# First gate and routing in one block, shared expert's weights stored in the layout of their use

### What does this kernel compute?

```python
def _L0_ffn_ref(hidden_states, gate_w, sgate_w, w13, w2, shared_gate_up_w, shared_down_w):
    ...
    shared = _silu_and_mul(x @ shared_gate_up_w.T) @ shared_down_w.T
    shared = shared * jax.nn.sigmoid(x @ sgate_w.T)
    router_logits = x @ gate_w.T
    routing_weights = jax.nn.softmax(router_logits.astype(jnp.float32), axis=-1)
    topk_w, topk_ids = jax.lax.top_k(routing_weights, TOP_K)
    def body(acc, ew):
        w13_e, w2_e, e = ew
        coef = jnp.sum(jnp.where(topk_ids == e, topk_w, 0.0), axis=-1)
        h = _silu_and_mul(x @ w13_e.T)
        return (acc + (h @ w2_e.T) * coef[:, None], None)
    ...
```

### Which lines change?

- `gate` for layer 0 and `routing` become one block, `gate_and_routing`. The routing's small tables load at the start. `G` has half the tiles, so ScalarE waits for GpSimd from tile 8 on. The routing's PSUM tiles are views of the gate's.
- The one-hot operands become float16 (`ohp`, `ohs`, `colh`). The tables that one partition computed (`scm`, `se`, `ws`) come from two small matmuls (`begun`, `sew`, `ptab`).
- The first stage splits 52 chunks of the 16 experts (1360 wide, the last 272) and 11 chunks of the shared expert (1536 wide, loaded in 2 to 4 pieces), which go to a tensor of their own, `w_sh`.
- Each shared chunk is then one load of both parts. Four are issued at the start of the block, the other seven between the stores of `xn`.
- `gate` for layer 1 keeps what it did there, in a function without the router.

```diff
 def ssm_first(nc, d, X, y_ssm):
-        NCH = NST // 2
+        CR = 1360
+        NRC = (E * WE + CR - 1) // CR
+        NCH = NRC + CSH
-        LAST = (1, 4, 6, 9, 11, 14, 16, 18, 20, 22, 24, 26, 28)
-        CW = NEX * WE // NCH
+        LAST = (1, 4, 6, 9, 11, 14, 16, 18, 20, 22, 24, 27)
...
+        def load_piece(eng, j):
+            w, k = d["w_all"], j % 2
+            if j < NRC:
+                eng.dma_start(wst[:, k, 0:width(j)], w[:, j * CR:j * CR + width(j)]).then_inc(w_in[k], 16)
+                return
+            up = wst[:, k, 0:HK * 2 * P].rearrange("p (k i) -> p k i", i=P)
+            for a, n, e, i in shared_pieces(j - NRC):
+                of = w[:, (E + e) * WE:(E + e + 1) * WE]
+                eng.dma_start(up[:, :, a:a + n], of[:, 0:HK * 2 * IE].rearrange("p (k i) -> p k i", i=IE)[:, :, i:i + n])\
+                   .then_inc(w_in[k], 16)
+                o = HK * 2 * IE + i // P * H
+                eng.dma_start(wst[a:a + n, k, HK * 2 * P:WC], of[i % P:i % P + n, o:o + H]).then_inc(w_in[k], 16)
+
+        def store_piece(eng, j):
+            k = j % 2
+            for z, part in enumerate((whi, wlo)):
+                to = (d["w_hi"], d["w_lo"])[z][:, j * CR:j * CR + width(j)] if j < NRC else d["w_sh"][:, shared_place(j - NRC), z, :]
+                eng.dma_start(to, part[:, k, 0:width(j)]).then_inc(w_out[k], 16)
...
+def gate_and_routing(nc, d, X, y_ssm, r):
-        G = m.sb("G", [P, TT, L])
+        G = m.sb("G", [P, TT // 2, L])
...
-        ohp = m.sb("ohp", [P, 4, P])
-        ohs = m.sb("ohs", [P, 4, NSTEP])
+        ohp = m.sb("ohp", [P, 4, P], F16)
+        ohs = m.sb("ohs", [P, 4, NSTEP], F16)
+        turn = m.sb("turn", [P, E])
+        begun = m.sb("begun", [P, 2, E])
+        sew = m.sb("sew", [P, 2])
+        colh = m.sb("colh", [P, P], F16)
+        flat = [t[:].rearrange("p k t -> p (k t)") for t in pt]
+        pr_, pc, pi, ptab = flat[0][:, 0:TT * E], flat[1][:, 0:TT * E], flat[2][:, 0:NSTEP], flat[3][0:1, :]
...
             @block.sync
             def _(sp):
+                sp.dma_start(ident[:], d["ident"]).then_inc(loaded, 16)
+                sp.dma_start(wr[:], d["w_router"].rearrange("(k p) n -> p k n", p=P)).then_inc(loaded, 16)
                 for dst, n in [(tri, "tri"), (ones, "ones"), (e_of, "e_of"), (thr, "thr"), (col, "col"), (tok, "tok")]:
-                    sp.dma_start(dst[:], d[n]).then_inc(loaded, 16)
-                sp.dma_start(turn[:], d["turn"]).then_inc(loaded, 16)
-                for c in range(CSH):
-                    for z, src in enumerate((d["w_hi"], d["w_lo"])):
...
+                    sp.dma_start(dst[:], d[n]).then_inc(r_loaded, 16)
+                sp.dma_start(turn[:], d["turn"].to_broadcast([P, E])).then_inc(r_loaded, 16)
+
+                def shared(c):
+                    to = 2 * shared_place(c) * WC
+                    sp.dma_start(r["Wreg"][:, to:to + 2 * WC], d["w_sh"][:, shared_place(c)].rearrange("p z n -> p (z n)"))\
+                      .then_inc(r["sw_in"][c], 16)
+
+                for c in range(4):
+                    shared(c)
+                for i in range(TT):
+                    sp.wait_ge(xn_rdy, i + 1)
+                    sp.dma_start(r["xn_d"][i * P:(i + 1) * P, :], xn[:, i % 4, :]).then_inc(xn_out[i % 4], 16)
+                    if i + 4 < CSH:
+                        shared(i + 4)
...
             @block.vector
-                dve.wait_ge(loaded, 112)
+                dve.wait_ge(r_loaded, 112)
+                own(V.tensor_copy(colh[:], col[:]))
+                dve.wait_ge(lg_out, 1)
...
+                V.tensor_copy(r["first"][:], start[0:1, :])
+                own(V.tensor_scalar(begun[:, 0, :], start[:], tok[:, 0:1], None, ALU.is_le))
+                own(V.tensor_tensor(begun[:, 1, :], begun[:, 0, :], turn[:], ALU.mult))
+                V.reduce_sum(sew[:], begun[:], AX.X).then_inc(se_rdy, 1)
                 for g in range(TT * TOPK):
...
-                    V.tensor_scalar(ohp[:, g % 4, :], col[:], pp[:, i, k:k + 1], None, ALU.is_equal)
-                    V.tensor_scalar(ohs[:, g % 4, :], col[:, 0:NSTEP], stf[:, i, k:k + 1], tok[:, i:i + 1],
+                    V.tensor_scalar(ohp[:, g % 4, :], colh[:], pp[:, i, k:k + 1], None, ALU.is_equal)
+                    V.tensor_scalar(ohs[:, g % 4, :], colh[:, 0:NSTEP], stf[:, i, k:k + 1], tok[:, i:i + 1],
                                     ALU.is_equal, ALU.mult).then_inc(oh_rdy, 1)
-                own(V.tensor_tensor(scm[:], start[0:1, :].unsqueeze(1).to_broadcast([1, NSTEP, E]),
-                                    col[0:1, 0:NSTEP].unsqueeze(2).to_broadcast([1, NSTEP, E]), ALU.is_le))
-                own(V.reduce_sum(se[:], scm[:], AX.X))
...
+                dve.wait_ge(tab_rdy, 1)
+                V.tensor_copy(r["tab"][0:1, :, :], ptab[:, 0:2 * NSTEP].rearrange("p (a n) -> p a n", a=2))
...
             @block.tensor
+                pe.wait_ge(se_rdy, 1)
+                for q in range(2):
+                    mm = nc.tensor.matmul(ptab[:, q * NSTEP:(q + 1) * NSTEP], sew[:, q:q + 1], ident[:, 0:NSTEP],
+                                          start=True, stop=True)
+                mm.then_inc(tab_rdy, 1)
...
 def experts_and_ssm(nc, d, r, X, y_ssm):
-                        pe.wait_ge(r["sw_in"][c], 64 * len(shared_pieces(c)))
+                        pe.wait_ge(r["sw_in"][c], 16)
```

More of the change, by code:

```diff
@@ L513, in ssm_first, with width, loads, in_count @@
         AHEAD = 2
-        def cut(w, j):
-            return w[:, j * CW:(j + 1) * CW]
+        def width(j):
+            return min(CR, E * WE - j * CR) if j < NRC else WC
+        def loads(j):
+            return 1 if j < NRC else 2 * len(shared_pieces(j - NRC))
+        def in_count(j):
+            return 16 * sum(loads(i) for i in range(j % 2, j + 1, 2))
+        def load_piece(eng, j):
[15 more added lines that the diff above has]
+                eng.dma_start(to, part[:, k, 0:width(j)]).then_inc(w_out[k], 16)
         def chunk(b, at):
@@ L569, in _ @@
                 for k in range(2):
-                    sp.wait_ge(w_out[k], 16 * NCH)
+                    sp.wait_ge(w_out[k], 32 * ((NCH + 1 - k) // 2))
                 sp.wait_ge(S.y_dram, 16 * B)
@@ L641, in scaled @@
                     act.wait_ge(hi_rdy, j + 1)
-                    nc.scalar.activation(wst[:, k, :], wst[:, k, :], ACT.Copy, scale=WS).then_inc(ws_rdy, 1)
+                    w = wst[:, k, 0:width(j)]
+                    nc.scalar.activation(w, w, ACT.Copy, scale=WS).then_inc(ws_rdy, 1)
                 S.act_start(act)
@@ L705, in low @@
                         pool.wait_ge(w_out[j % 2], 32 * (j // 2))
-                    nc.gpsimd.tensor_tensor(wlo[:, j % 2, :], wst[:, j % 2, :], whi[:, j % 2, :],
+                    k, n = j % 2, width(j)
+                    nc.gpsimd.tensor_tensor(wlo[:, k, 0:n], wst[:, k, 0:n], whi[:, k, 0:n],
                                             ALU.subtract).then_inc(lo_rdy, 1)
@@ L717, in ssm_first, with gate, _ @@
         m.clear()
-def gate(nc, l, d, X, y_ssm, r):
+def gate(nc, d, X, y_ssm, r):
     with ExitStack() as ctx:
-        m = Mem(nc, ctx, f"gate{l}")
+        m = Mem(nc, ctx, "gate1")
+        ident = m.sb("ident", [P, P])
+        Y = m.sb("Y", [P, TT, L])
+        st = m.sb("st", [P, 2, TT, 6])
+        mv = m.sb("mv", [P, TT, 2])
+        sd = m.sb("sd", [P, TT])
+        rstd = m.sb("rstd", [P, TT])
+        nmr = m.sb("nmr", [P, TT])
+        eps = m.sb("eps", [P, 1])
+        G = m.sb("G", [P, TT, L])
+        pt = [m.ps(f"pt{i}", [P, KC, P]) for i in range(4)]
+        loaded = m.sem("loaded")
+        y_in = [m.sem(f"y_in{i}") for i in range(B)]
+        eps_rdy = m.sem("eps_rdy")
+        st_rdy = m.sem("st_rdy")
+        mv_rdy = m.sem("mv_rdy")
+        sd_rdy = m.sem("sd_rdy")
+        rs_rdy = m.sem("rs_rdy")
+        ln_rdy = m.sem("ln_rdy")
+        g_rdy = m.sem("g_rdy")
+        yg_rdy = m.sem("yg_rdy")
+        tr_rdy = m.sem("tr_rdy")
+        x_rdy = m.sem("x_rdy")
+        with nc.Block() as block:
+            @block.sync
+            def _(sp):
+                sp.dma_start(ident[:], d["ident"]).then_inc(loaded, 16)
+            @block.vector
+            def _(dve):
+                nc.vector.memset(eps[:], EPS).then_inc(eps_rdy, 1)
+                for i in range(TT):
+                    nc.vector.bn_stats(st[:, 0, i, :], X[:, i, :]).then_inc(st_rdy, 1)
+                for i in range(TT):
+                    dve.wait_ge(st_rdy, i + 1)
+                    nc.vector.bn_aggr(mv[:, i, :], st[:, 0, i, :]).then_inc(mv_rdy, 1)
+                dve.wait_ge(sd_rdy, 1)
+                nc.vector.reciprocal(rstd[:], sd[:]).then_inc(rs_rdy, 1)
+                dve.wait_ge(rs_rdy, 1)
+                nc.vector.scalar_tensor_tensor(out=nmr[:], in0=mv[:, :, 0], scalar=-1.0, in1=rstd[:],
+                                               op0=ALU.mult, op1=ALU.mult).then_inc(ln_rdy, 1)
+                for b in range(B):
```

(196 more changed lines are left out.)

85 lines of the change are left out of this document (8 added, 77 removed).

### What did one profiled run look like?

One profiled execution on the slowest core, in us unless ns is written; L12 is line 12 of the kernel. 1 busy time (PEld: TensorE's weight loads), 2 busy tenths in 40 slices (PEclk: granted clock), 3 DMA queues, 4 the chain that ended last, 5 costly groups with the idle time before them and its releaser, 6 DMA issues. The chain is left out here.

```text
span 2213.5 us, 27156 instructions
## 1 busy us (share of the span) xinstructions
PE 1629.5 (74%) x8480; PEld 944.7 (43%) x8502; DVE 1754.3 (79%) x2275; ACT 1160.7 (52%) x1773; POOL 1339.9 (61%) x648
## 2 busy tenths in 40 slices
PE   4475666756638558889888889999999990016998
PEld 1122222212217545666566556665556660003554
DVE  2999999999955847997799758887488885856886
ACT  5676776666633025443544365554555550734776
POOL 2679878789952003995399518886168883752111
PEclk7787988889976579999999999999999995557999
DMA  7546546356442820001000333444434227640000
GB/s 264 192 144 212 178 160 213 128 193 203 171 153 77 161 74 6 11 11 39 10 11 1 127 131 118 167 158 162 156 115 166 79 76 307 178 152 6 20 25 29
DMA packets 127144, 264.63 MB, mean 120 GB/s; under 512 B 44546, under 2 KB 48386, under 8 KB 121794
## 3 DMA queue, kind: packets, MB, share of 16 engines
q1 hardware_dynamic: 93890, 184.24, 24.7%
q0 software_dynamic: 11520, 37.76, 5.7%
q10 hardware_dynamic: 21600, 40.90, 5.0%
HBM read 180.41 MB, written 82.44 MB: 119 GB/s over the span
## 5 line engine op out<-in xcount | busy, mean ns | idle before, releaser
L483 POOL TENSOR_TENSOR ssm_hs<-ssm_hs,ssm_Cs 128x1024 f32<-128x1024 f32 x128 | 314.1, 2463 | 88.3 <-DVE ssm_hs L450 88.3
L483 POOL TENSOR_TENSOR moe_hs<-moe_hs,moe_Cs 128x1024 f32<-128x1024 f32 x128 | 301.5, 2356 | 54.7 <-DVE moe_hs L450 53.6
L450 DVE TENSOR_TENSOR_SCAN moe_hs<-moe_dA,moe_bu 128x1024 f32<-128x1024 f32 x128 | 292.5, 2285 | 21.2 <-ACT moe_dA L364 12.7
L473 POOL TENSOR_TENSOR moe_U<-moe_U,moe_hs 128x1024 f32<-128x1024 f32 x128 | 301.8, 2358 | 6.4
L450 DVE TENSOR_TENSOR_SCAN ssm_hs<-ssm_dA,ssm_bu 128x1024 f32<-128x1024 f32 x128 | 291.6, 2279 | 0.1
L296 PE MATMUL ssm_pY<-ssm_hs,ssm_ident 128*128 128x512 f32 x512 | 272.3, 659 | 4.2 <-POOL ssm_hs L483 4.2
L1246 PE MATMUL moe_pgu<-moe_xsh,all_Wreg 128*128 128x256 f16 x1408 | 248.5, 275 | 1.1 <-DVE moe_hsl L1483 0.8
L1296 PE MATMUL moe_pgu<-all_Wreg,moe_xth 128*128 x1280 | 243.6, 313 | 0.0
L706 POOL TENSOR_TENSOR ssm_wlo<-ssm_wst,ssm_whi 128x1360 f16<-128x1360 f32 x64 | 190.4, 2975 | 44.3 <-ACT ssm_wst L642 44.3
L364 ACT ACTIVATE ssm_dA<-ssm_dlt,ssm_A 128x511 f32<-128x511 f32 x256 | 167.9, 709 | 63.8 <-DVE ssm_hs L450 60.9
L1246 PE MATMUL moe_pgu<-moe_xsl,all_Wreg 128*128 128x256 f16 x704 | 193.7, 275 | 0.0
(11 more groups left out here) (248 smaller groups left out, 3471.9 us busy)
## 6 DMA issues: line engine op xcount, KB each, us to landing
ssm_wst<-in_w_all SPq DMA_DIRECT2D x64, 680.0 KB, 4.9
w_hi<-ssm_whi SPq DMA_DIRECT2D x64, 340.0 KB, 2.3
w_lo<-ssm_wlo SPq DMA_DIRECT2D x64, 340.0 KB, 3.1
y_d<-moe_yo ACTq DMA_DIRECT2D x80, 256.0 KB, 3.1
all_Wreg<-w_hi SPq DMA_DIRECT2D x16, 1088.0 KB, 5.5
all_Wreg<-w_lo SPq DMA_DIRECT2D x16, 1088.0 KB, 8.8
ssm_Cs<-c_d SPq DMA_DIRECT2D x64, 256.0 KB, 5.3
gate_Y<-y_ssm ACTq DMA_DIRECT2D x8, 1024.0 KB, 9.4
```

What stands on the lines that cost most here:

```text
L450: self.nc.vector.tensor_tensor_scan(self.hs[:, j, :, :].rearrange("p k t -> p (k t)"), self.dA[:, q, :, :].rearrange("p k t -> p (k t)"), ...
L473: self.nc.gpsimd.tensor_tensor(Y, Y, self.hs[:, j, :, :], ALU.add).then_inc(self.acc_done, 1)
L483: self.nc.gpsimd.tensor_tensor(self.hs[:, j, :, :], self.hs[:, j, :, :], self.Cs[:, i:i + 1, :].to_broadcast([P, HC, L]), ALU.mult)\
```

### What were the times without the change?

| what | before |
|---|---|
| time, median of 3 runs | 2215.22 us (2215.13 to 2220.52) |
| the profiled execution, its time | 2215.32 us |
| its span in the trace | 2213.5 us |
| VectorE, GpSimd, TensorE busy share of the span | 79%, 61%, 74% |
| last scan of the first SSM ends | 628.6 us |
| first operation of the first gate (VectorE) | 646.15 us |
| first operation of the routing (VectorE) | 724.09 us |
| last operation of the routing (VectorE) ends | 780.3 us |
| first matmul of the shared expert (TensorE) | 801.12 us |

### What happened to the run time?

Run time went down by 0.6%.

The kernel takes 2203.36 us (median of 5 runs, 2202.29 to 2204.42) against 2215.22 us before (median of 5 runs, 2213.64 to 2222.07): 11.9 us less. The ratio is 0.994, with a 95% interval from 0.9925 to 0.9956. The profiled execution's span went from 2213.5 to 2202.2 us.

| stretch | before, us | after, us | difference |
|---|---|---|---|
| start to the gate's first operation | 646.15 | 645.37 | -0.8 |
| to the routing's first reduction, its first operation on the logits | 77.94 | 73.51 | -4.4 |
| to the first one-hot | 22.16 | 23.11 | +0.9 |
| the one-hots, to the next operation | 27.35 | 23.89 | -3.5 |
| to VectorE's first operation in the experts' block | 8.39 | 3.42 | -5.0 |

The account below looks back on a forecast made before the run. The prediction took the serial stretch from the first stage's end to the experts' first matmuls as the bound; -5.5 - 8 - 4.5 - 1 + 6 = -13 us gave 2202 us, 8 in 10 between 2193 and 2212.

Parts of the forecast that it names:

- the block boundary: Router's last matmul to routing's start: one block with the small loads done early removes about 5.5 us.
- the one-hots: Routing's one-hot stretch: TensorE sets the pace; float16 halves its records, 0.30 us per pair instead of 0.43, saving 8 us.
- the tables: One-row table operations behind the one-hots: shrink by 6.5 us, less some 2 us for new work, saving 4.5 us.
- the first stage: SSM stage at the kernel's start: one chunk fewer behind its last scans, saving 1 us.
- the loads between the stores: Gate: seven 768 KB loads among the xn stores make the last layernorm and router end about 6 us later.
- The layout of the shared weights: SyncE's shared-weight issues: 11 instead of 56 saves nothing by itself, since they end before VectorE's last step.
- The strongest way to the other side: Queue moves loads at half rate, router ends 20 us later, float16 gives nothing: 2224 us; chance of slower 0.07.

### Why was the prediction right?

The forecast was a sum: the block boundary 5.5 us less, the one-hots 8 us less, the tables 4.5 us less, the first stage 1 us less, the router 6 us later: 13 us less, 2202 us. Measured were 11.9 us less, 2203.36 us. The direction and the total came out. That the total came out so closely was luck: the one-hots gave 4.5 us less than forecast, and in the two traces compared the router came 1.4 us later in the gate instead of 6 us, and these two errors cancelled.

The main cause of the measured gain is that the serial chain between the router's last matmul and the experts, in which VectorE works or waits, got shorter in two places. Putting the gate and the routing in two blocks again, with the seven small loads at the start of the second, cost 6.0 us (2209.35 us). Putting the routing's old arithmetic back, with float32 one-hots and the table on one partition, cost 8.0 us (2211.39 us). The two make 14 us. Against them stand the loads between the stores, which cost 2.8 us in the gate in a pair of traces whose router matmuls ran at the same clock.

- The boundary, forecast 5.5 us: right, it gave 5.9 us. Before, VectorE began the routing 6.4 us after the router's last matmul, released by the last of seven small loads; in one block it begins 0.5 us after.
- The one-hots, forecast 8 us: mis-sized, they gave 3.5 us, and the mechanism was only half right. The step said that TensorE set the pace with two float32 records of 0.216 us per matmul, and that VectorE would need 0.30 us per pair in float16. With half of the matmuls left out, pairs in float32 came no faster than 0.43 us. So VectorE's own time already was 0.43 us; the two engines had the same pace, and halving the records alone could gain nothing. In float16 VectorE does set the pace, as forecast (TensorE's weight loads wait 0.27 us for it), but it needs 0.37 us per pair, not 0.30: from start to start the two operations take 0.16 and 0.21 us, where they took 0.20 and 0.23 us in float32.
- By the Trainium skill, "VectorE: DVE Perf Modes", section "The perf-mode tier table (the rule you actually need)", `tensor_scalar` on SBUF operands runs at twice the base rate in float32 and at four times in the 16-bit type bf16. By the formula in that page's section "The TRN2 errata — SBUF-src ops pay a fixed extra latency per instruction", with the element count divided by that rate at 0.96 GHz and float16 taken at the rate of bf16, an estimate of the saving is 33 ns for 128 elements and 21 ns for 80, 3.5 us for 64 pairs. The trace agrees with the saving, 3.5 us, but not with the formula's whole durations: 128 elements in float16 would take 94 ns by it, and the next operation starts 160 ns later. The same section says that the formula under-predicts the duration of a single operation.
- The tables, forecast 4.5 us: near, they gave 4.0 us. The time from the last one-hot to the experts' block fell from 8.4 to 3.4 us, while the added small operations and a ScalarE table load now waited for took 0.9 us ahead of the one-hots. The operations themselves saved more, 6.0 us behind the one-hots; the wait at the next boundary, which the forecast left out, grew by 1.1 us.
- The loads between the stores, forecast 6 us later: the mechanism was right, the size too large. VectorE waited for the stores, and the last layernorm ended 4.6 us later than before. Of that 2.8 us reached the router's end in a pair of traces whose groups of matmuls ran at the same clock in the same order, and 4.4 us in a second such pair, whose run without the loads between had the old layout too. That less than 4.6 us arrives fits with TensorE being behind the layernorm already: before, the router's last matmul ended 16 us after the last `xn`. Between the profiled executions of before and after it was only 1.4 us, because the last group of router matmuls took 3.73 us there instead of 6.85 us. In the kernel's time the cost is too small to tell: with the seven loads behind the stores the kernel took 2202.02 us, within the spread of after.
- By the Trainium skill, "DMA: Bandwidth & Descriptors", section "Queues, rings and completion order", each DMA engine consumes the descriptors of one issuing engine's ring in their order. The trace agrees: the stores landed 4.3 us after their issue with the loads between them, and 2.5 us with the loads behind (medians).
- The first stage, forecast 1 us less: the gate began 0.8 us earlier. That isn't the layout's work: with the old chunks, and the rest of the change, it began at 645.33 us against 645.37, and in the other traces with the new chunks at 644.8 to 645.8 us. So this term came out by luck, and what brought the 0.8 us stays open.
- The layout of the shared weights, forecast to save nothing in the routing: right. With the old layout and 56 pieces, and the seven loads behind the stores, the kernel took 2201.63 us against 2202.02 us with the new one. SyncE issued the last piece 33 us ahead of the routing's end.

The strongest way to the other side, a queue at half the rate and nothing from float16, at 2224 us, was far from what happened: in 680 to 700 us the DMA engines moved 369 GB/s, no less than the 342 GB/s that the forecast's 2.3 us for 768 KB come to, and float16 gave its 3.5 us.

The rest of the kernel, 1.5 us longer after, varies more than that between executions (1410.1 to 1413.9 us in the five traces of kernels that have after's code there and all its matmuls), so nothing is made of it.

### What carries over to other kernels?

- In a serial stretch, look at what the next block first loads, not only at the barrier between blocks. In the kernel before, SyncE's first issue came 1.9 us after the last operation, and VectorE started 4.1 us after that issue, released by the last of seven small loads; in the kernel split again these were 0.3 and 5.5 us. Merge the blocks, or issue the next block's constants early; no run here tried the early loads without the merge.
- When two engines alternate, equal pace is no proof of which one binds. Take work from one of them alone and see whether the other speeds up; only then put a price on relieving it.
- Don't put large loads between stores that someone waits for; here they held up the layernorm by 4.6 us, and behind the last store they cost nothing that the kernel's time shows. A layout that only spares an engine with slack, as SyncE here, gains no time.

### What did the runs show that was not expected?

TensorE's granted clock in the gate differs from execution to execution of the same instructions. A group of 32 router matmuls takes 3.64 to 3.75 us, or 6.85 us, or something between (4.27 us), and which group gets which differs between two traces of the kernel after. Busy time by stretch in these two traces (us; PE, PEld, DVE, ACT, POOL busy with counts; granted clock of PE; DMA share; GB/s), first the trace of after:

```profile
700.00:704.00 4.00, 2.90 (x14) 2.21 (x13) 1.65 (x5) 1.76 (x3) 0.00 (x0) 0.50 0.69 259
704.00:711.00 7.00, 7.00 (x35) 7.00 (x34) 2.01 (x5) 0.59 (x1) 0.00 (x0) 0.50 0.51 189
711.00:718.00 7.00, 7.00 (x48) 6.58 (x48) 0.00 (x0) 2.34 (x4) 0.00 (x0) 0.73 0.00 0
```

and the same stretches in the second trace of the same kernel:

```profile
700.00:704.00 4.00, 3.67 (x34) 3.39 (x33) 2.34 (x6) 2.15 (x4) 0.00 (x0) 1.00 0.96 361
704.00:711.00 7.00, 7.00 (x42) 6.58 (x42) 0.68 (x2) 1.99 (x4) 0.00 (x0) 0.62 0.37 136
711.00:718.00 7.00, 6.37 (x30) 6.26 (x30) 0.10 (x1) 0.93 (x3) 0.00 (x0) 0.50 0.00 0
```

The clock stood at 0.50 (1.2 GHz) with TensorE busy all through 704 to 711 us in the first, and at 1.00 (2.4 GHz) in 700 to 704 us in the second. The last group's time alone differs by 3.1 us with it (3.73 or 6.85 us), as much as the cost of the loads between the stores; a difference of that size in one pair of traces says nothing until the groups are compared at the same clock.

The wait of VectorE at the next boundary, behind the routing, grew from 1.70 us before to 2.76 us after, and was 2.76 to 2.79 us in all six runs. In every trace what released it stands at line 91, the block in which SyncE clears the semaphores of the block just left: 9 of the routing before, 35 of the merged block. Whether the clearing makes the 1.1 us was not tried.
